# Linear attention in chunks of 32 tokens, and a mixing stage in features by tokens

**Profiler page.** How to read it: one execution, slowest core, us unless ns; L and a number is a source line. 1 busy time by engine, 2 the same in 40 slices (tenths; PEclk the granted TensorE clock), 3 DMA queues, 4 the chain that set the end, 5 groups by cost and what they waited for, 6 DMA issues and landing times.

```text
span 859.2 us, 23537 instructions
## 1 busy us (share of the span) xinstructions
PE 580.7 (68%) x9972; PEld 428.2 (50%) x9972; DVE 608.6 (71%) x1216; ACT 344.6 (40%) x857; POOL 335.4 (39%) x379
## 2 busy tenths in 40 slices
PE   4899999799999999999868898955000000000777
PEld 3678888566766667666656554742000000000765
DVE  4367777277677776777085534589999899998776
ACT  2666666423323233230322112276654454443234
POOL 3558876112213120010300013014778778788200
PEclk9989999899999999999985999976555555555677
DMA  5100000000000000000000120000000000000001
GB/s 189 23 5 15 15 12 10 12 3 3 16 2 3 15 3 4 3 3 4 2 1 1 46 54 0 2 2 1 0 0 0 0 0 0 1 0 0 2 1 49
DMA packets 8072, 10.82 MB, mean 13 GB/s; under 512 B 1296, under 2 KB 5648, under 8 KB 7840
## 3 DMA queue, kind: packets, MB, share of 16 engines
q1 hardware_dynamic: 7968, 9.33, 4.1%
HBM read 6.15 MB, written 1.08 MB: 8 GB/s over the span
## 4 chain that ended last, share of the span: by engine, by line
PE 52%; DVE 23%; issue 14%; POOL 5%; ACT 4%; DMA 1%; SPq 0%; DVEq 0%; POOLq 0%
PE PS L614 7%; PE PS L587 5%; PE PS L367 4%; PE PS L339 4%; PE PS L353 4%; PE PS L519 3%; PE PS L754 3%; DVE arena L670 3%; PE PS L606 2%; PE PS L767 2%; PE PS L523 2%; DVE arena L1304 2%; PE PS L303 2%; DVE arena L1312 2%; PE PS L768 2%
## 5 line engine op out<-in xcount | busy, mean ns | idle before, releaser
L670 DVE TENSOR_TENSOR arena<-PS,C 128x512 f32<-128x512 f32 x160 | 102.9, 685 | 61.6 <-PE PS L587 60.8
L971 PE MATMUL PS<-arena 64*64 64x8 f32 x112 | 8.4, 256 | 196.6 <-DVE arena L1356 192.7
L1088 ACT ACTIVATE arena<-arena 128x128 f32<-128x128 f32 x256 | 81.8, 390 | 94.7 <-DVE arena L1312 94.7
L971 PEld LDWEIGHTS PS<-arena 64*64 64x64 f32 x112 | 7.1, 213 | 199.4 <-DVE arena L1324 194.2
L614 PEld LDWEIGHTS PS<-arena 128*64 128x64 f32 x2560 | 86.1, 137 | 24.2 <-issue 20.6
L614 PE MATMUL PS<-arena 128*64 128x18 f32 x2560 | 92.7, 211 | 0.0
L721 POOL TENSOR_TENSOR arena<-arena 128x256 f32<-128x256 f32 x16 | 11.7, 731 | 204.8 <-DVE arena L690 204.8
L1174 POOL TENSOR_TENSOR arena<-arena 128x1024 f32<-128x1024 f32 x32 | 75.1, 2348 | 42.1 <-DVE arena L1312 42.1
L437 POOL TENSOR_TENSOR arena<-arena 128x512 f32<-128x512 f32 x64 | 66.5, 1039 | 37.9 <-DVE arena L420 37.3
L411 DVE TENSOR_TENSOR arena<-PS,C 128x512 f32<-128x512 f32 x64 | 43.8, 686 | 25.9 <-PE PS L339 25.9
L587 PE MATMUL PS<-arena 32*64 32x256 f32 x1280 | 55.5, 403 | 6.7 <-DVE arena L670 5.8
(11 more groups left out here) (249 smaller groups left out, 1377.3 us busy)
## 6 DMA issues: line engine op xcount, KB each, us to landing
W<-wpack SPq DMA_DIRECT2D x1, 2532.5 KB, 9.7
arena<-arena SPq DMA_DIRECT2D x128, 16.0 KB
arena<-carry_in SPq DMA_DIRECT2D x4, 512.0 KB, 7.8
X<-x SPq DMA_DIRECT2D x4, 256.0 KB, 3.6
out<-X SPq DMA_DIRECT2D x4, 256.0 KB, 2.3
C<-cpack SPq DMA_DIRECT2D x1, 273.0 KB, 6.0
wkv<-wkT SPq DMA_DIRECT2D x1, 64.0 KB, 9.8
wkv<-wvT SPq DMA_DIRECT2D x1, 64.0 KB, 10.9
```

The costliest lines, as they stand in the source:

```text
L670: e.tensor_tensor(AT[n % 4].rearrange("p (b h t) -> p b h t", b=2, h=4), PS[:, b0:b0 + 2, 0:256].rearrange("p b (h t) -> p b h t", h=4), t ...
L1088: e.activation(Ra[:, cols], Rs[(t - 1) % 4][:, cols], ACT.Copy, scale=alp[:, t, h:h + 1]).then_inc(l_Ra, 1)
```

**Old kernel.**

| what | value |
|---|---|
| median of 3 runs | 855.66 us (854.83 to 858.12) |
| the profiled execution | 861.13 us, of which the span is 859.2 us |
| TensorE matmul busy | 580.7 us (68%) |
| VectorE busy | 608.6 us (71%) |
| ScalarE / GpSimd busy | 344.6 / 335.4 us |
| window 40 to 165 us (local attention): TensorE / VectorE busy | 119.6 / 86.9 us |
| window 165 to 406 us (linear attention): TensorE / VectorE busy | 231.9 / 175.4 us of 241 |
| window 406 to 456 us (mixing, layer norm): TensorE / VectorE busy | 40.0 / 21.9 us of 50 |

**Reference program.**

```python
q, k, v = heads(x @ Wq.T), heads(x @ Wk.T), heads(x @ Wv.T)
k_loc, v_loc = heads(x @ Wkl.T), heads(x @ Wvl.T)
local_out = local_attention(q, k_loc, v_loc, 64)      # softmax over the last 64 tokens
glob = chunked_causal_linear_attention(q, k, v, chunk=128)
scale_w = softmax(haar_scale)
for lvl in range(4):                                  # running means in blocks of 2, 4, 8, 16
    k_lvl = causal_block_mean(k, 2 ** (lvl + 1)) @ haar_Wk[lvl].T
    v_lvl = causal_block_mean(v, 2 ** (lvl + 1)) @ haar_Wv[lvl].T
    glob += scale_w[lvl] * chunked_causal_linear_attention(q, k_lvl, v_lvl, chunk=128)
# linear attention: phi = elu + 1; out_t = phi(q_t) . sum_{s<=t} phi(k_s) v_s / (phi(q_t) . sum phi(k_s))
diff = local_m - glob_m
gate_h = silu(concatenate([x, diff], -1) @ Wg.T + bg)
alpha = sigmoid(gate_h @ Wgo.T + bgo)
mixed = alpha * local_m + (1.0 - alpha) * glob_m
return mixed @ Wo.T + bo                              # then residual, layer norm, MoE, second layer
```

**Change tried.** Chunks of linear attention have 32 tokens instead of 64, so four state updates a tile instead of two. Heads are stored so that each quarter of the 128 partitions of an output holds the 32 tokens of a chunk for four heads. The mask of the scores takes one instruction a level instead of two. GpSimd writes, per tile, the global part and the difference side by side, and VectorE turns them with `transpose` (blocks of 32x32); the mixing stage works on that layout without turns on TensorE, with alpha broadcast over the partitions and the projection of the global part and of the weighted difference added in PSUM. The columns of some weights are reordered (`slots`), by copies on GpSimd, in access patterns and in four DMAs.

```diff
-                    for c in range(2):
-                        o = (8 * c + h // 2) * DE
-                        m = e.matmul(PS[CH * (h % 2):CH * (h % 2) + CH, 6 + j % 2, o:o + DE],
-                                     probT[u % 2][:, hh * P + CH * c:hh * P + CH * c + CH],
-                                     v9l[:, 2 * j + c, h, :], ...)
+                    for c in range(SC):
+                        o = (4 * c + hh) * DE
+                        m = e.matmul(PS[32 * g:32 * g + 32, 6 + j % 2, o:o + DE],
+                                     probT[u % 2][:, hh * P + CQ * c:hh * P + CQ * c + CQ],
+                                     v9l[:, 2 * j + c // 2, 4 * g + hh, :], ...)
...
-                for c in range(2):
-                    r = slice(CH * c, CH * c + CH)
+                for c in range(SC):
+                    r = slice(CQ * c, CQ * c + CQ)
                     e.activation(V9[j % 2][r, c, l0:l0 + n, :]..., kv[r, :, 1, :]..., ACT.Copy).then_inc(d_v9, 1)
...
 # linear_pe: state, once per chunk c of 32
+                        m = e.matmul(PS[32 * g:32 * g + 32, 6, GE * l:GE * (l + 1)],
+                                     KF[j % 2][r, 1, l, 32 * g:32 * g + 32], V9[j % 2][r, c, l, GE * g:GE * (g + 1)],
 # scores
+                for c in range(SC):
+                    for g in range(4):
+                        m = e.matmul(PS[CQ * c:CQ * c + CQ, g, 0:P],
+                                     KF[j % 2][r, 0, l, CQ * c:CQ * c + CQ],
+                                     qbd[(j // 4) % 2][r, :, t0:t0 + CQ], ...)
 # values
+                for i in range(4):
+                    for g in range(4):
+                        h = 4 * g + i
+                        m = e.matmul(out_cols(part)[32 * g:32 * g + 32, l - OUT[part][1], :, i * DE:(i + 1) * DE],
+                                     AT[n % 4][:, h * CQ:(h + 1) * CQ], V9[j % 2][:, :, l, h * DE:(h + 1) * DE], ...)
 # carried
+                    for g in range(4):
+                        m = e.matmul(out_cols(part)[r, :, c, :], qf[r, t0:t0 + CQ], SB[r, k % NSB, a:b, :], ...)
...
 # linear_pe, one tile
-                    if l != 3 and j + 1 < NT:
+                    if l < 3 and j + 1 < NT:
                         prep_pe(e, j + 1, l)
                     if l + 1 < LV:
                         scores(j, l + 1)
-                    values(j, 2 * l)
...
+                    if l == 3:
+                        carried(j, 0)
+                    if l < SC:
+                        state(j, l)
+                    if l >= 3 and j + 1 < NT:
+                        prep_pe(e, j + 1, l)
+                    values(j, l)
+                    if l + 1 == LV:
+                        if j + 1 < NT:
+                            e.wait_ge(d_kT, 2 * j + 4)
+                            scores(j + 1, 0)
+                        carried(j, 1)
...
 # linear_dve
+                e.tensor_tensor(AT[n % 4].rearrange("p (g n) -> p g n", g=4), PS[:, 0:4, 0:P],
+                                tri4[:, :].rearrange("p (o n) -> p o n", o=1).to_broadcast([P, 4, P]), ALU.mult)
+            def turn(j):
+                e.wait_ge(d_gd, j + 1)
+                e.transpose(gdT(j), gdr[j % 2]).then_inc(d_gT, 1)
...
 # mixer_pe
+            def gate(q):
+                e.matmul(PS[:, q % 2, :], w("WgTa"), hslice(q), start=True, stop=False)
+                e.matmul(PS[:, q % 2, :]..., w("WgTb"), gdT4(q, 1), start=False, stop=True).then_inc(e_g, 1)
+            def logit(q):
+                e.matmul(PS[:, 6 + q % 2, :], bc(w("WgoT"), [P, P]), gh[q % 2], start=True, stop=True).then_inc(e_al, 1)
+            def project(q):
+                for i in range(4):
+                    e.matmul(PS[:, 4 + q % 2, i * P:(i + 1) * P], gdT(4 * q + i)[:, 0:P], w("WoT"), ...)
+                e.wait_ge(e_mix, q + 1)
+                for i in range(4):
+                    m = e.matmul(PS[:, 4 + q % 2, i * P:(i + 1) * P], gmx[q % 2][:, i * P:(i + 1) * P], w("WoT"), ...)
+                m.then_inc(e_out, 1)
+            for q in range(NQ + 2):
+                if q == NQ - 1:
+                    keep_warm(e, 2, 12)
+                if q < NQ:
+                    gate(q)
+                if 1 <= q <= NQ:
+                    logit(q - 1)
+                if q >= 2:
+                    project(q - 2)
```

More of the change, by code:

```diff
@@ L25 @@
 CH = 64
+SC, CQ = 4, 32
+NSB = 8
 PAD = 64
@@ L127, in program @@
         V9.append(as_vals(take(vals_)))
-        SB = take(4 * LV * NH * DE).rearrange("p (s l n) -> p s l n", s=4, l=LV)
+        SB = take(NSB * LV * SC * DE).rearrange("p (s l n) -> p s l n", s=NSB, l=LV)
         den = take(3 * LV * NH).rearrange("p (s l h) -> p s l h", s=3, l=LV)
@@ L131, in program, with gdT, gdT4 @@
         hsw = sb("hsw", [P, 4 * LV])
-        gmask = sb("gmask", [P, NH * DE])
-        pos[0] = 4 * SEG * 2 + 2 * NB * T + NT * P
[L135 to L140, removed]
+        wqk = sb("wqk", [P, 2, P])
+        quart, lane = sb("quart", [P, SC]), sb("lane", [P, SC])
+        gmask, tri4 = sb("gmask", [P, SC * DE]), sb("tri4", [P, P])
+        gdr = [take(2 * P) for _ in range(2)]
+        turned = [qT, take(NT * P)]
+        def gdT(j):
+            return turned[j // 8][:, 2 * P * (j % 8):2 * P * (j % 8) + 2 * P]
+        def gdT4(q, i):
+            return turned[q // 2][:, 1024 * (q % 2):1024 * (q % 2) + 1024].rearrange("p (j i t) -> p i j t", j=4, i=2)[:, i, :, :]
+        pos[0] = 4 * SEG * 2 + 2 * NB * T + NT * P
+        sga, gh, gal, gmx = ([take(512) for _ in range(2)] for _ in range(4))
         pos[0] = 0
@@ L217, in program @@
         b_sw, b_klT_pad, v9_zero, v9_ones = sem("b_sw"), sem("b_pads"), sem("v9_zero"), sem("v9_ones")
-        c_qbd = [sem(f"c_qbd{i}") for i in range(NQ)]
-        d_qbd = [sem(f"d_qbd{i}") for i in range(NQ)]
+        c_qbd = [sem(f"c_qbd{i}") for i in range(2)]
+        d_qbd = [sem(f"d_qbd{i}") for i in range(2)]
         c_S, c_add, c_max, c_sub, c_P, c_T, c_PT, c_O, c_rec, c_loc = (
@@ L223, in program @@
         hm_s = sem("hm_s")
-        d_half = sem("d_half")
+        w_slots = sem("w_slots")
+        d_half, d_car, d_gd, d_gT, wk_in = sem("d_half"), sem("d_car"), sem("d_gd"), sem("d_gT"), sem("wk_in")
         d_st, d_Sb, d_S, d_A, d_av, d_div, d_quo, d_glob = (
             sem("d_" + n) for n in ("st", "Sb", "S", "A", "av", "div", "quo", "glob"))
-        e_diff, e_dT, e_dTs, e_g, e_gh, e_al, e_alpha, e_mix, e_mT, e_mTs, e_out = (
-            sem("e_" + n) for n in ("diff", "dT", "dTs", "g", "gh", "al", "alpha", "mix", "mT", "mTs", "out"))
+        e_g, e_sg, e_gh, e_al, e_alpha, e_mix, e_out = (
+            sem("e_" + n) for n in ("g", "sg", "gh", "al", "alpha", "mix", "out"))
         y_out = sem("y_out")
@@ L325, in local_pe, with combined @@
         def local_pe(e):
+            def combined(n):
+                for l in range(LV - 1):
+                    m = e.matmul(PS[:, 7, l * P:(l + 1) * P], w("W" + n), slots(w("HB" + n)[:, l * P:(l + 1) * P]),
+                                 start=True, stop=True, skip_group_check=True)
+                m.then_inc(b_comb, 1)
             def scores(v):
@@ L381, in local_pe @@
                     keep_warm(e, 7, 4)
-                    e.matmul(PS[:, 7, :], w("Wk"), w("HBk"), start=True, stop=True).then_inc(b_comb, 1)
+                    combined("k")
                 elif u == 1:
@@ L386, in local_pe @@
                     e.wait_ge(b_w5, 1)
-                    e.matmul(PS[:, 7, :], w("Wv"), w("HBv"), start=True, stop=True).then_inc(b_comb, 1)
+                    combined("v")
                 turn(u)
@@ L554, in prep_dve, with out_cols @@
             e.scalar_tensor_tensor(kf, ephi, 1.0, kf, ALU.min, ALU.add).then_inc(d_phi, 1)
[L556 to L562, removed]
+        OUT = [(4, 0, 3), (5, 3, 5)]
+        GE = SC * DE
+        def out_cols(part):
+            bk, a, b = OUT[part]
+            return PS[:, bk, 0:(b - a) * SC * GE].rearrange("q (l c n) -> q l c n", c=SC, n=GE)
@@ L575, in state @@
                 m.then_inc(d_st, 1)
             def scores(j, l):
-                if 5 * j + l >= 1:
-                    e.wait_ge(d_A, 10 * j + 2 * l)
+                n = LV * j + l
+                if n >= 1:
+                    e.wait_ge(d_A, n)
                 if j % 4 == 0 and l == 0:
[L582 to L589, removed]
-                                     start=True, stop=True, skip_group_check=True)
-                    if g % 2 == 1:
-                        m.then_inc(d_S, 1)
@@ L594, in values @@
[L594 to L609, removed]
-                e.wait_ge(d_A, n + 1)
[L611 to L616, removed]
-                m.then_inc(d_av, 1)
@@ new lines, in scores, with values @@
+                m.then_inc(d_S, 1)
+            def values(j, l):
+                n = LV * j + l
+                part = l // 3
+                first = l == OUT[part][1]
+                if first and j > 0:
+                    e.wait_ge(d_quo, 2 * j - 1 + part)
```

(127 more changed lines are left out.)

189 lines of the change are left out of this document (60 added, 129 removed).

**After the run.** New time over old: 1.1507, so slower.

The changed kernel takes 987.82 us (median of 4 runs, 980.11 to 995.83) against 855.6 us before (median of 4, with one more run than in the table of before). The slowest of the four, 995.83 us, counts as a slow run and is left out of the ratio, which is 1.1507, with a 95% interval of 1.1462 to 1.1553. The profiled execution took 988.97 us, its span is 987.2 us.

What follows compares the result with a forecast made beforehand. TensorE was taken to bound linear attention. From 856 us, 19 us less there, 14 less in mixing and 3 more for local values and setup copies gave 826 us, range 803 to 850.

Steps and rivals of the forecast that it cites:

- The step that failed: Local attention: values matmuls double in number, half as wide, all of a unit in one column group, +1 us.
- its rival: Local attention: narrow values keep 41 ns a matmul, 0.66 us more on each of 64 units, 42 us, 866 us; slower 0.09.
- The linear stage: Linear attention: a tile takes 13.8 us instead of 15.0 us, sixteen of them 19 us less.
- 12.3 us of TensorE's work: Linear-attention tile: 15.0 us, values -2.9, state updates +1.1, smaller carried products and fewer waits -0.9 us.
- 1.5 us of waiting for the key bank: Linear-attention tile: two fills held 2.3 us each by ScalarE's copies, against about 1.6 us of other TensorE work, +1.5 us.
- The mixing stage: Mixing: TensorE turns and their copies go, gate starts without waiting for the last tile; 44 us becomes about 30, -14 us.
- The 2 us more for setup: Setup: its copies add 2 us.
- The halved masks on VectorE: Linear attention: halving VectorE's ten masks of 0.685 us a tile only removes idle time, as VectorE waits for scores.

**Why the prediction was wrong.**

**The main cause.** The values matmuls of local attention were put, all 16 of a unit, into one column group of the array (they write the same 32 output partitions). In the kernel as changed a unit's values took 1.11 us instead of 0.59 us at full clock, 33 us in all, and with this mix of work the granted clock fell to 1.2 GHz for the rest of the stage, which makes up the remaining 88 us; local attention and setup grew by 120.9 of the 128.0 us. With that part alone put into the old kernel the time was 980.79 us against 857.19 us; with the same matmuls going to the four column groups in turn the changed kernel took 862.58 us.

**The step that failed** is the one that said of local attention's values: twice the number, half as wide, all of a unit in one column group, +1 us. It named the condition and priced it wrongly, without a row for the price. +1 us for 2048 records instead of 1024 at 41 ns comes to about 21 ns a record: it lets the price fall with the width. Measured at full clock, a record of half the width takes 37 ns with one column group and 14 ns with four in turn; the width took next to nothing off, and the order of the groups decided. Turning the partitions of the output from head group to chunk is all that lies between the two. The Trainium skill bears on this: "TensorE: Matmul & The Clock Gate" (🎯 Why this matters for your kernels) says for matmuls that use less than the array's 128 columns to let each output land in a column group of its own, so that they run at the same time. This case agrees, with 14 against 37 ns.

**The second fault of that step is the clock.** Neither the forecast nor its rival had a term for it, and it cost more than twice the pace. Four warming matmuls a unit (work whose result nobody uses) held the clock at 1.00 in local attention and gave 922.69 us with nothing else changed. What in the new mix let the clock fall is not shown.

**The rival came near in its mechanism.** The sentence on how the time could end on the slower side said that the narrow local values keep the 41 ns of one matmul, 42 us more, 866 us. The pace was 37 ns and its cost 33 us; without a term for the clock the rival, too, lay 122 us under the measured time.

**The linear stage was forecast 19 us shorter and came out 19.9 us longer.** The forecast made a tile of 12.3 us of TensorE's work (15.0 - 2.9 + 1.1 - 0.9) and 1.5 us of waiting for the key bank (the one PSUM bank through which the keys and values of the next tile pass), 13.8 us. The work came out as said: in seven tiles that ran at full clock from end to end, of the changed kernel and of two more with the same linear stage, TensorE was busy 12.0 to 12.3 us. What failed is the wait. Those tiles took 15.6 us on average, so TensorE stood still for 3.4 us in each, and not for the reason given alone: in the whole stage of the changed kernel it waited 12.9 us for the key bank, where 24 us (1.5 us a tile) had been said, but 27.8 us went to gaps without any wait that the profile shows, of which the linear stage before had none and the sum no term. That leaves 0.7 us of the 16.3 us that a tile took for the granted clock, 0.85 instead of 1.00, which had no term either.

No single one of these sets the stage, as three kernels showed on top of the changed kernel with its column groups in turn (stage 267.2 us, clock 0.81). With the key bank emptied by two copies of ScalarE instead of four the bank's wait was gone, but the gaps rose from 25.5 to 36.9 us; the stage fell by 16.4 us, with the clock up from 0.81 to 0.88, so that part of the gain is the clock's. With 14% of TensorE's matmuls left out there were 5.0 us of gaps, but the bank's wait rose from 16.8 to 26.0 us, the clock fell to 0.74, and the stage fell by 10.1 us. With warming in the linear stage the clock rose to 0.96 and the stage fell by 8.2 us. The same stage unchanged took 260.5 to 267.2 us in three kernels, so the last two are hardly beyond what one execution can show. What the gaps wait for is, as far as the traces can tell, the next instructions: all 195 of them in six kernels ended 1.2 to 1.6 us after 16 KB of instructions had landed. No run changed that supply by itself.

**The mixing stage was right:** 44 us had been forecast to become 30 us, and from the end of the linear stage's matmuls to the first router matmul it took 29.3 us instead of 44.5 us; the first gate matmul started as the last matmul of the linear stage ended, where it had started 7.7 us after it. The 2 us more for setup did not come: the first score started at 36.9 us instead of 38.1 us. The halved masks on VectorE, which waits for TensorE there anyway, gave nothing that can be seen.

**What to carry to other kernels.**

When a layout is changed, ask of every small matmul which column group its neighbours in program order use: narrow outputs are only cheap when successive ones go to different groups, and a price from another loop holds only with that loop's order. Put a price on the clock as well: a stage that runs at full clock can lose it when its matmuls change, even with TensorE never idle, and a halved clock slows all of the stage, not only the new matmuls. When an experiment takes a wait away, compare the granted clock of both runs before the gain is put down to the wait. And look at the stages that a change of layout touches in passing; here the one that was only rearranged cost six times what the stage that was redesigned lost.

**What the runs showed of the hardware.**

The clock fell with TensorE busy all the time. The windows of the changed kernel around the fall:

```profile
56.00:60.00 4.00, 4.00 (x95) 3.46 (x93) 2.44 (x6) 1.74 (x5) 2.16 (x3) 1.00 0.02 4
60.00:64.00 4.00, 4.00 (x91) 3.52 (x89) 1.91 (x4) 1.74 (x4) 2.65 (x3) 0.89 0.02 6
64.00:68.00 4.00, 4.00 (x51) 3.31 (x50) 2.44 (x6) 1.64 (x4) 3.07 (x3) 0.50 0.00 0
```

TensorE was busy 4.00 of 4.00 us ahead of the fall, as in the same stage of the kernel before, where the clock stayed at 1.00. It had been doing the same turns and scores, values of 37 ns each with one column group in use, and one warming matmul every 4.49 us (54.26, 58.75) where the kernel before had one every 3.45 us. Four warming matmuls a unit held 1.00, and so did the four column groups in turn with no more warming a unit; which trait of the mix let it fall is not shown. The Trainium skill, "TensorE: Matmul & The Clock Gate" (Loop structure matters more than you think), puts the loss of warmth down to long waits for data between matmuls. This case differs: the clock fell with no wait between them, so the absence of idle time in the profile was no sign that it would hold.

In the linear stage of the changed kernel the gaps without a wait come at an even distance. The timeline of TensorE at full clock (start us, us, line, instruction, idle before):

```profile
389.44 0.51 PE L586 MATMUL PS<-arena 32*32 32x36 f32 x35 [0.95 <-issue]
...
393.09 0.33 PE L586 MATMUL PS<-arena 32*32 32x36 f32 x16 [0.91 <-issue]
...
396.84 0.43 PE L618 MATMUL PS<-arena 128*32 128x36 f32 x26 [1.25 <-issue]
...
400.57 0.27 PE L586 MATMUL PS<-arena 32*32 32x36 f32 x2 [0.79 <-issue]
```

They end 3.65 to 3.75 us apart, in the middle of a loop. The queue for instructions moved five packets of 16 KB in the 20 us from 385 to 405, at about the same distance; its GB/s in steps of 0.5 us:

```profile
GB/s 0 0 0 33 0 0 0 0 0 0 0 33 0 0 0 0 0 0 33 0 0 0 0 0 0 0 33 0 0 0 0 0 0 0 33 0 0 0 0 0
```

Over the stage it moved 68 packets, 1.11 MB, against 43 packets, 0.70 MB, in the linear stage before, which has no such gaps; with 14% of TensorE's matmuls left out it moved 58. The trace's records of single packets tie the two together: in the six kernels with the new linear stage, all 195 gaps without a wait ended 1.2 to 1.6 us after a packet of instructions had landed. So TensorE resumes there when the next instructions have come, as far as a trace can show it; not every packet has its gap (31 gaps for 68 packets in the changed kernel). No run changed the supply by itself, and it is not the one limit of the stage: with 14% fewer matmuls the stage fell by 10.1 us, and not by 14%.
